# One-hot comparisons in pieces of two rows in a recommender kernel

### What does this kernel compute?

```python
hist_emb = item_emb[0][hist_ids]                       # 512 x 200 rows of 64
attn_in = concatenate([q, hist_emb, q - hist_emb, q * hist_emb], axis=-1)
score = _mlp3(attn_in, A1, a1, A2, a2, A3, a3)[..., 0]
w = softmax(where(hist_mask <= 0, -1e9, score)) * maskf      # then normalized again
hist_att = (w[..., None] * hist_emb).sum(1)
author_pool = _mean_pool(item_emb[1][hist_author_ids], maskf)
tag_pool = _mean_pool(item_emb[7][hist_tag_ids], maskf)
base = concatenate([...features..., hist_att, author_pool, tag_pool, q * hist_att, q - hist_att])
# three cross layers and a three-layer network on base, then one output per request
```

### Which lines change?

Each comparison of a step, one instruction over all eight rows, becomes four instructions of two rows each. The elements, the values and the signal after the last one are the same.

```diff
+    OHW = 2
...
                 for comp, (oh, n) in enumerate(((oh_lo, P), (oh_hi, NHI))):
-                    code = idT[0:LH, comp, 2 * VS * s:2 * VS * s + 2 * VS, :] if isinstance(s, int) else \
-                        idT[0:LH, comp, bass.ds(s * (2 * VS), 2 * VS), :]
-                    i = v.tensor_tensor(oh[0:LH, j % 2, :, :].rearrange("l v (m d) -> l v m d", d=2),
-                                        iota[0:LH, comp, 0:n].rearrange("l (m d) -> l m d", d=2).unsqueeze(1)
-                                        .to_broadcast([LH, 2 * VS, n // 2, 2]),
-                                        code.unsqueeze(2).to_broadcast([LH, 2 * VS, n // 2, 2]), ALU.is_equal)
+                    for w in range(0, 2 * VS, OHW):
+                        code = idT[0:LH, comp, 2 * VS * s + w:2 * VS * s + w + OHW, :] if isinstance(s, int) else \
+                            idT[0:LH, comp, bass.ds(s * (2 * VS) + w, OHW), :]
+                        i = v.tensor_tensor(oh[0:LH, j % 2, w:w + OHW, :].rearrange("l v (m d) -> l v m d", d=2),
+                                            iota[0:LH, comp, 0:n].rearrange("l (m d) -> l m d", d=2).unsqueeze(1)
+                                            .to_broadcast([LH, OHW, n // 2, 2]),
+                                            code.unsqueeze(2).to_broadcast([LH, OHW, n // 2, 2]), ALU.is_equal)
                 i.then_inc(oh_ok, 1)
```

### What did one profiled run look like?

How to read it: one execution, slowest core, us unless ns; L and a number is a source line. 1 busy time by engine, 2 the same in 40 slices (tenths; PEclk the granted TensorE clock), 3 DMA queues, 4 the chain that set the end, 5 groups by cost and what they waited for, 6 DMA issues and landing times.

```text
span 1242.7 us, 24591 instructions
## 1 busy us (share of the span) xinstructions
PE 1115.3 (90%) x7370; PEld 719.8 (58%) x7370; DVE 612.8 (49%) x1741; ACT 748.7 (60%) x1814; POOL 919.0 (74%) x882
## 2 busy tenths in 40 slices
PE   2568999999997999969987899988998999999988
PEld 1344667656764566546755566655755666666543
DVE  6546564646463545535354363535455564654411
ACT  2587775767574665746555574666566675776111
POOL 6788777777777777777777777777777777777720
PEclk9978999999998999989989899998989899999999
DMA  8897358678888888888888888888888888873620
GB/s 136 57 78 95 26 27 27 27 29 28 27 27 27 27 26 27 27 27 27 26 27 27 27 27 26 27 28 27 27 27 27 28 26 27 26 68 27 120 11 1
DMA packets 51882, 44.32 MB, mean 36 GB/s; under 512 B 18929, under 2 KB 36434, under 8 KB 51730
## 3 DMA queue, kind: packets, MB, share of 16 engines
q0 software_dynamic: 28240, 29.94, 74.0%
q1 hardware_dynamic: 21418, 12.44, 3.7%
q10 hardware_dynamic: 2072, 0.10, 0.1%
HBM read 42.01 MB, written 0.00 MB: 34 GB/s over the span
## 4 chain that ended last, share of the span: by engine, by line
POOL 42%; PE 32%; issue 16%; DMA 6%; DVE 2%; ACT 1%; POOLq 0%; SPq 0%; ACTq 0%; DVEq 0%
POOL emb L366 36%; PE ps L510 10%; PE ps L474 7%; PE ps L486 5%; POOL parts L366 5%; DMA Sc<-srow 4%; PE ps L496 3%; PE ps L521 2%; PE ps L615 2%; DMA emb<-in_L_rec_item_emb,istage 1%; PE ps L461 1%; PE ps L533 1%; PE ps L656 1%; DMA parts<-in_r_hist_ids 0%; DMA parts<-in_L_rec_ctx_emb,cat_x 0%
## 5 line engine op out<-in xcount | busy, mean ns | idle before, releaser
L366 POOL DMA_INDIRECT emb<-in_L_rec_item_emb,istage x800 | 840.3, 1050 | 243.8 <-issue 242.0
L510 PE MATMUL ps<-h,A2s 128*128 128x400 f32 x1024 | 420.2, 534 | 0.0
L742 ACT ACTIVATE h<-ps,qbias 128x200 f32<-128x200 f32 x1024 | 353.3, 429 | 107.7 <-PE ps L474 89.8
L474 PE MATMUL ps<-embT,wq 64*128 64x200 f32 x2048 | 265.8, 370 | 69.6 <-ACT h L742 46.1
L763 ACT ACTIVATE h<-ps,vecT 128x400 f32<-128x400 f32 x256 | 152.3, 595 | 192.9 <-PE ps L510 192.9
L474 PEld LDWEIGHTS ps<-embT,wq 64*128 64x128 f32 x2048 | 179.4, 194 | 144.7 <-issue 92.3
L510 PEld LDWEIGHTS ps<-h,A2s 128*128 128x128 f32 x1024 | 189.3, 205 | 125.6 <-issue 55.2
L486 PE MATMUL ps<-oh_hi,oh_lo 100*128 100x98 bf16 x2048 | 228.2, 295 | 3.7 <-ACT cnt L752 2.3
L979 DVE TENSOR_TENSOR oh_lo<-iota,idT 100x1024 bf16<-100x1024 bf16 x256 | 175.6, 686 | 104.5 <-PE ps L486 97.8
L486 PEld LDWEIGHTS ps<-oh_hi,oh_lo 100*128 100x128 bf16 x2048 | 168.3, 133 | 68.7 <-issue 65.8
L1033 DVE CUSTOM_DVE_ANT_0 junk<-ps,embT 128x200 bf16<-128x200 f32 x256 | 83.5, 364 | 239.2 <-PE ps L533 239.2
(11 more groups left out here) (147 smaller groups left out, 500.5 us busy)
## 6 DMA issues: line engine op xcount, KB each, us to landing
emb<-in_L_rec_item_emb,istage POOLq DMA_INDIRECT x800, 7.2
embT<-in_L_rec_item_emb SPq DMA_DIRECT2D x12, 448.0 KB, 8.4
Sc<-srow SPq DMA_DIRECT2D x128, 3.1 KB
parts<-in_L_rec_D SPq DMA_DIRECT2D x1, 2048.0 KB, 9.9
parts<-in_L_rec_D POOLq DMA_DIRECT2D x1, 1280.0 KB, 9.8
embT<-in_L_rec_item_emb SPq DMA_DIRECT2D x2, 384.0 KB
parts<-in_L_rec_A SPq DMA_DIRECT2D x2, 256.0 KB, 4.6
mrow<-in_r_hist_mask SPq DMA_DIRECT2D x32, 12.5 KB
```

The source lines that it names most:

```text
L366: pool.indirect_dma_start(out=dst, out_offset=None, in_=table, in_offset=bass.IndirectOffsetOnAxis(ap=idx, axis=0)).then_inc(done, 16)
L474: i = mm(ps[:, BZ1 + h, L * m:L * m + L], wq[E * h:E * h + E, j % 2, P * m:P * m + P], embT[E * h:E * h + E, u, L * j:L * j + L], start=Tr ...
L510: i = mm(z2, A2s[:, c, :], h1[:, (j - 1) % 2, c, :], start=(c == 0), stop=(c == HK - 1))
L742: i = nc.scalar.activation(h1[:, j % 2, m, L * h:L * h + L], ps[:, BZ1 + h, L * m:L * m + L], ACT.Relu, bias=bias)
```

### How fast was the old version?

| | |
|---|---|
| median of 3 runs | 1250.22 us (1248.47 to 1251.55) |
| profiled execution, own time | 1244.58 us |
| its span in the trace | 1242.7 us |
| mean granted TensorE clock | 0.952 of full speed |
| busy, TensorE matmul | 1115.3 us (90%) |
| busy, GpSimd | 919.0 us (74%) |
| busy, ScalarE | 748.7 us (60%) |
| busy, VectorE | 612.8 us (49%) |
| chain that ended last | GpSimd 42%, TensorE 32%, issue 16%, DMA 6%, VectorE 2% |

### What was expected?

It took TensorE to bound the end: at most 9.8 us of gather waits and perhaps 3 us of slowed matmuls gained, a few us of VectorE lost, net about 10 off 1250.2, giving 1240 us, range 1227 to 1256.

### What happened to the run time?

Slower: a run takes 0.58% more time than it did.

The changed kernel is slower, by a little and clear of the noise: 1257.81 us (1254.0 to 1258.91, 7 runs) against 1250.22 us (1248.18 to 1251.6, 7 runs), a ratio of 1.0058 with a 95% interval of 1.004 to 1.0076. A second series, taken with the last experiments, gave 1.0046 (1.0027 to 1.0065).

The account below looks back on a forecast made before the run.

Parts of the forecast that it names:

- A gather that begins during a comparison waits for it: GpSimd's history gathers: one waits for VectorE's comparison in progress, getting in between two instructions; 0.29 us lost in one case.
- Pieces of a quarter should take away half or more of that, about 50 us of GpSimd: GpSimd's 800 history gathers, about 88 us shorter at 0.94 us each: quarter pieces should remove half or more.
- The end goes by TensorE: End of the kernel: TensorE, 90% busy, sets it with its back-to-back work, which stays.
- the 10 us that I had put for such a relief: Whole kernel: net gain of about 10 us off 1250.2, mostly TensorE's waits for gathers, at most 9.8 us.
- where I had put 3: TensorE: perhaps 3 us gained in matmuls slowed after a wait.
- VectorE's price: VectorE: six more instructions in 256 steps, about 0.1 us fixed each, add some 150 us, most of it hidden.
- The way to the other side that I named: VectorE's attention steps: 0.3 us per added instruction, some 100 us beyond idle, a quarter exposed, about 1275 us; slower 0.19.

Follow-up runs that it names:

- the last experiments: Changed kernel with a one-element memset in front of each piece, 0.9904 of the kernel before; changed kernel as it is, 1.0046.

### Why was the prediction wrong?

**The main cause.** The change was to make the 800 history gathers on GpSimd shorter, and they are not: 840.3 us before, 844.9 and 847.8 us in two traces of the changed kernel, 852.2 in one without the last feature gathers. The shorter hold-ups that the pieces took away came back as long ones.

In five of the eight traces on record GpSimd with its issue time is 80 to 94% of the chain that ended last, and the kernel then ends 139.5 to 140.7 us behind the start of its last history gather (less without the last feature gathers). In the two traces of the changed kernel that start comes 13.9 and 7.9 us later than before, and the span ends 9.5 and 4.7 us later; the medians lost 7.6 us (0.58%) and, in the second series, 5.8. The difference of 3 to 4 us is a lag of TensorE in the trace of the kernel before, which ended 143.9 us behind its last gather: a delay within it costs nothing. That fits six one-element tensor_tensors in each step of the kernel before, with whole comparisons: gathers of 844.6 us, a last one 4.3 us later, and no change of time (0.9988).

Longer gathers are 7.5 of the 7.9 us in the second trace, and only 4.6 of the 13.9 in the first, where GpSimd also stood idle 9.2 us more, for a reason that stays open. With one tiny memset in front of each piece the gathers took 789.8 us and the kernel 0.990 of the time before.

**What was right.** A gather that begins during a comparison waits for it. In the changed kernel one beginning 0.04 us into a row of pieces lost 0.12 us, less than one piece, where one beginning in a whole comparison lost 0.29. The Trainium skill, "SBUF — State Buffer", section "Who interferes with whom", says that a VectorE instruction with two SBUF inputs contends with a GpSimd instruction that reads SBUF, and that the port pair they share is an exclusive lock. The traces agree as to single instructions, with these 0.12 and 0.29 us.

**The step that failed: "Pieces of a quarter should take away half or more of that, about 50 us of GpSimd".** "That" are the 88 us by which the comparisons stretch the gathers; cut into quarters, they were to hold a gather for a quarter at most. I took it from one gather that got in between two instructions. Over the whole trace the medium losses (0.3 to 1.05 us) did fall, from 46.5 to 20.6 us; but losses above 1.05 us rose from 10 (13.5 us) to 31 (46.7 us). Such a gather starts ahead of or within a row of the eight pieces of a step and comes free only behind it, with a loss of 1.1 to 2.0 us. In 30 of the 31 it waited even for the instruction behind the row. And a row is longer than the two whole comparisons: 1.49 us from the first piece to what follows it, against 1.08, in the step whose row a cast follows. That the pieces themselves were small enough is shown by the run with a memset between them: there the 50 us came (840.3 - 789.8).

**"The end goes by TensorE."** This was read from one trace in which the two engines ended level; its own chain already had GpSimd at 42% and its issue time at 16%, against 32% for TensorE. In the kernel before without the last 16 feature gathers behind its loop, GpSimd and its issue time were 94% of the chain and TensorE waited 40.7 us for history gathers, not 9.8. So a longer stream costs as soon as it outlasts TensorE's lag of 3 to 4 us, while a shorter one gains only until TensorE bounds: with the memsets between the pieces the gathers took 50 us less and the time fell by 14.3 us (1244.33 to 1230.03). That is near the 10 us that I had put for such a relief, but by luck: I took nearly all of it from TensorE's 9.8 us of waits for gathers, and these fell to 5.4 us only, while its busy time fell from 1115.3 to 1103.0 us, where I had put 3. In the change itself the relief did not come at all.

**VectorE's price.** I estimated 0.1 us for each added instruction, 150 us in all, mostly hidden. It was 0.07 us: busy time rose by 109.9 us over 1536 instructions. That this time does no harm by itself was shown by six one-element tensor_tensors in each step of the kernel before (VectorE busy 722.8 us, as in the changed kernel, ratio 0.9988). Six memsets in their place (0.986) show it for the number of instructions, not for the time: VectorE was busy 636.0 us. The way to the other side that I named, 0.3 us an instruction in VectorE's queue, did not occur; the loss came through GpSimd.

**The tail.** From the first trace I suspected the gathers behind the loop, for which TensorE waited 14 us. Without the last 16 of them the changed kernel was still 1.0102 of the kernel before treated alike, so the tail hands the loss on and does not make it: the last history gather began 11.7 us later there, and the span ended 11.2 us later.

**What stays open.** Why one gather gets in between two pieces and another waits out the row is not settled. The traces do show where a hold-up ends. Counted from the gather's start as what it took beyond 0.944 us, it ends 0.13 us before the recorded end of a VectorE instruction, to within 0.02 us, in all 243 hold-ups above 0.06 us before the change and in 204 of 207 after it. Of the 31 long ones after it, one ends so with the last piece of a row and 30 with the instruction behind the row; 15 of these are the cast of the attention weights, which follows a row in one step of a block.

One difference between the rows goes with it. In that step the pieces of the first comparison last 0.27 us, in most others 0.28 to 0.29, and both start 0.20 us apart, so that neighbours overlap by 0.07 us in the one and 0.08 in the other. Between two pieces of the first comparison, waiting gathers got in 57 times, always at an overlap of 0.079 us or more, and were passed over 50 times, 47 of them at 0.072 or less. In the second trace they got in 52 times, at 0.077 or more, and were passed over 45 times, 42 of them at 0.072 or less. Between the pieces of the second comparison no such line shows, and no run changed the overlap, so this is a lead and not a cause.

Nor is it settled what the memset brings. In front of whole comparisons, three memsets cut the long losses from 10 to 5 and three tensor_tensors with two SBUF inputs from 10 to 2, so it is not the second SBUF input of the neighbour alone; between the pieces only the memset was tried. And in the first trace of the changed kernel GpSimd also waited 11.3 us for TensorE's transposes, where it was 1.5 before, and the transfers of the score rows stand in its chain ahead of these waits with up to 16.8 us at a time, against at most 10.1 before. Why they came late is not known; the other trace of the changed kernel has no such wait and is slower all the same.

### What carries over to other kernels?

Before an instruction is cut so that another engine can get in between, look in the timeline at many cases of the wait, not one: sort them by length and see what ends the longest. Pieces that follow each other directly can hold a neighbour off for the whole row and for the instruction behind it, and the row has grown by the fixed cost of each piece; a tiny instruction between them (0.06 us here) was worth 55 us of the other engine's time. Where two engines run level, take one trace's critical engine as a coin toss: a change that slows the other costs as soon as the lag between them is used up (3 to 4 us here), and one that speeds it up pays only to the next limit.

### What did the runs show of the hardware that was not expected?

A gather on GpSimd, 0.94 us undisturbed, took up to 2.97 us beside a row of short two-input bfloat16 tensor_tensors on VectorE, and 3.14 us in the changed kernel without the last feature gathers. A one-element memset in front of each of the eight instructions kept VectorE busy for 59 ns each and cut the gathers' total loss from 89.7 to 34.6 us. A one-element tensor_tensor took 153 ns. Three memsets in front of each whole comparison made the kernel 1.4% faster, where a loss of 0.6% or no change had been expected.

Either engine can be the one that the other waits for, and the load on the DMA engines goes with it. Two stretches of the same length show it (window, busy times of PE, PEld, DVE, ACT and POOL, granted clock, DMA share, GB/s), first of the kernel before, then of the changed kernel in its second series:

```profile
140.00:1050.00 910.00, 848.23 (x5924) 558.61 (x5922) 455.83 (x1334) 574.30 (x1454) 702.20 (x682) 0.96 0.85 27
```

```profile
140.00:1050.00 910.00, 851.74 (x6003) 562.01 (x5999) 558.09 (x2666) 584.06 (x1473) 703.36 (x679) 0.97 0.45 27
```

The same 27 GB/s keep the DMA engines busy 85% of the time in one and 45% in the other. Over the whole span GpSimd's queue kept them busy 64 to 74% of the time in the three traces in which TensorE's longest total wait was for the relu, and 34 to 41% in the five in which it was for gathers. In the first trace as a whole, where GpSimd was ahead, TensorE waited 46.1 us for ScalarE's relu and 9.8 for gathers; in the second, where it was behind, 6.7 and 47.4. What sets which of the two a run takes was not tried.
